# Moving the first norm's modulation from GpSimd to VectorE, and half of two batches' normalisation from ScalarE to GpSimd

**Profiler page.** The page is one execution under the profiler, slowest core; times in us unless marked ns, Lnnn a source line. Parts: engine busy times, 40 slices in busy tenths (PEclk is TensorE's granted clock), DMA queues, the critical chain, the costliest instruction groups (busy, mean ns, idle before and its releaser), DMA issues.

```text
span 194.7 us, 4030 instructions
## 1 busy us (share of the span) xinstructions
PE 166.9 (86%) x1388; PEld 117.2 (60%) x1388; DVE 146.0 (75%) x438; ACT 116.6 (60%) x267; POOL 103.6 (53%) x109
## 2 busy tenths in 40 slices
PE   0688899699799899998989996797786898989794
PEld 0364464464564576587867882143444897889793
DVE  2899969999999679969999985698695634142073
ACT  3186989999979954460689989540432553443200
POOL 5387999819604000393999892000678873573400
PEclk9996999999999999999999999999999999999999
DMA  5978820000000000000322352400126378517656
GB/s 119 380 234 256 268 65 0 0 0 0 0 3 2 0 0 0 5 2 0 111 108 108 113 190 80 162 0 0 30 54 198 100 173 234 129 17 214 221 213 221
DMA packets 15076, 19.51 MB, mean 100 GB/s; under 512 B 2512, under 2 KB 9936, under 8 KB 15056
## 3 DMA queue, kind: packets, MB, share of 16 engines
q1 hardware_dynamic: 13968, 17.94, 28.2%
q0 software_dynamic: 1088, 1.31, 3.6%
HBM read 12.69 MB, written 6.55 MB: 99 GB/s over the span
## 4 chain that ended last, share of the span: by engine, by line
PE 32%; DVE 23%; POOL 15%; issue 14%; ACT 9%; DMA 5%; SPq 0%; POOLq 0%; DVEq 0%; ACTq 0%
DVE conv L1193 14%; PE bank L1090 8%; POOL gate_z L494 8%; PE bank L987 4%; POOL rstd L411 4%; ACT xn L537 3%; ACT xhat L537 3%; PE bank L1109 3%; PE bank L876 2%; DVE st L1167 2%; PE bank L973 2%; PE bank L904 2%; DMA xs<-in_x 2%; PE bank L1074 2%; DMA gate_z<-norm_rows,slot_row 2%
## 5 line engine op out<-in xcount | busy, mean ns | idle before, releaser
L1193 DVE SCALAR_TENSOR_TENSOR conv<-u,vec,conv 128x127 f32<-128x127 f32 (+5 forms) x48 | 42.7, 935 | 1.6 <-ACT conv L630 1.1
L411 POOL TENSOR_TENSOR rstd<-var,minus_half 128x8 f32<-128x8 f32 (+1 forms) x16 | 21.8, 1364 | 22.1 <-DVE var L1175 16.7
L494 POOL DMA_INDIRECT gate_z<-norm_rows,slot_row x16 | 16.9, 1057 | 22.1 <-DVE slot_row L1384 17.6
L761 PE MATMUL bank<-win_t,ident 128*128 128x128 f32 (+1 forms) x86 | 26.8, 445 | 0.0
L761 PEld LDWEIGHTS bank<-win_t,ident 128*128 128x128 f32 x86 | 13.4, 198 | 9.2 <-issue 8.8
L1090 PE MATMUL bank<-gate_z,conv 128*128 128x128 bf16 x288 | 16.6, 219 | 1.7 <-issue 1.7
L876 PE MATMUL bank<-xn_t,win_t 128*128 128x512 f32 x32 | 16.2, 613 | 1.6 <-ACT xn_t L562 1.6
L1090 PEld LDWEIGHTS bank<-gate_z,conv 128*128 128x128 bf16 x288 | 16.1, 98 | 2.2 <-issue 2.2
L1109 PE MATMUL bank<-gate_z,experts 128*128 128x128 f32 x128 | 16.2, 278 | 1.3 <-issue 1.3
L987 PE MATMUL bank<-wout_g,y 128*128 128x128 f32 x128 | 16.3, 281 | 0.7 <-DVE y L1306 0.7
L537 ACT ACTIVATE xhat<-hs,neg_shift,rstd 128x128 f32<-128x128 f32 x28 | 11.5, 483 | 8.6 <-POOL neg_shift L413 8.6
(11 more groups left out here) (211 smaller groups left out, 351.0 us busy)
## 6 DMA issues: line engine op xcount, KB each, us to landing
experts<-in_w SPq DMA_DIRECT2D x48, 128.0 KB, 3.1
norm_rows<-xhat SPq DMA_DIRECT2D x8, 256.0 KB, 2.1
sum_rows<-hs SPq DMA_DIRECT2D x8, 256.0 KB, 2.2
hs<-sum_rows SPq DMA_DIRECT2D x8, 256.0 KB, 5.2
out<-hs SPq DMA_DIRECT2D x7, 256.0 KB, 2.5
xs<-in_x SPq DMA_DIRECT2D x3, 512.0 KB, 6.4
xs<-in_x SPq DMA_DIRECT2D x2, 256.0 KB, 4.0
y<-in_w_mod SPq DMA_DIRECT2D x1, 384.0 KB, 4.6
```

The costliest lines, as they stand in the source:

```text
L411: ins = pool.tensor_tensor(r, var[:, kind, b, j0:j0 + n], minus_half[:, 0:n], ALU.pow)
L494: pool.indirect_dma_start(out=picked[:, t // B, t % B, :], out_offset=None, in_=norm_rows, in_offset=bass.IndirectOffsetOnAxis(ap=slot_row ...
L761: pe.matmul(dest[:, 0:n], ident[:, :], win_t[:, 0:n], start=True, stop=True)
L1193: ins = dve.scalar_tensor_tensor(out=out, in0=seen, scalar=tap, in1=out, op0=ALU.mult, op1=ALU.add)
```

**Timings so far.**

| | before |
|---|---|
| median of the runs | 195.95 us |
| profiled execution, its span | 196.51 us, 194.7 us |
| VectorE (DVE) busy | 146.0 us (75%) |
| ScalarE (ACT) busy | 116.6 us (60%) |
| GpSimd (POOL) busy | 103.6 us (53%) |
| TensorE (PE) busy | 166.9 us (86%) |
| convolution taps (L1193), 48 operations | 42.7 us, mean 935 ns |

**Computes.**

```python
mod = (_silu(c) @ wmod).reshape(4, 6, 1, -1)
sa, ca, ga, sb, cb, gb = (mod[:, i] for i in range(6))   # gates ga, gb are held away from zero
h = _layernorm(x) * (1 + ca) + sa                  # first norm, modulated
# block: second norm, projection, causal convolution, linear scan, gate, projection
xn = _layernorm(h, ln_gamma, ln_beta)
x_part, z = split(xn @ W_in.T)
x_conv = silu(causal_depthwise_conv(x_part, conv_w, conv_b))
# state = state @ A.T + u_t @ Bm.T; out = (xc_t + state @ Cm) * sigmoid(z_t)
x = x + ga * (ys @ W_out.T)
h = _layernorm(x) * (1 + cb) + sb
x = x + gb * experts(h)                            # router, 32 tokens for each of 16 experts
```

**Change tried.** VectorE modulates batches two to four (numbers 1 to 3 in the code), each just ahead of its second statistics, both halves. ScalarE normalises only the first half of the rows of batches three and four; GpSimd normalises the second half with four operations of 128 elements a partition, and tells VectorE through a new semaphore. GpSimd keeps the modulation of the first half of batch one.

```diff
+            def late_norm(b):
+
+                pool.wait_ge(in_x[b], 16)
+                pool.wait_ge(h_ready, H_READY[b - 1][1])
+                for j in range(HALF, STEPS):
+                    ins = pool.tensor_scalar(xhat[:, j, :], xs[:, b, j, :], neg_mean[:, 0, b, j:j + 1],
+                                             rstd[:, 0, b, j:j + 1], ALU.add, ALU.mult)
+                ins.then_inc(xhat_late_ready, 1)
...
-            modulated(0)
+            modulated_first()
             power(0, 1, 0, STEPS, FIRST_VAR[1])
             power(1, 0, 0, STEPS, SECOND_VAR[0])
-            modulated(1)
             power(0, 2, 0, STEPS, FIRST_VAR[2])
             for b in range(1, B):
                 if b == 1:
                     power(0, 3, 0, STEPS, FIRST_VAR[3])
                 power(1, b, 0, STEPS, SECOND_VAR[b])
                 if b + 1 < B:
-                    modulated(b + 1)
+                    late_norm(b + 1)
...
-                    if b + 2 < B:
+                    if b + 2 < B and m == 0:
                         first_norm(b + 2, m)
...
+            def modulated(b):
+
+                dve.wait_ge(mod_ready, b + 1)
+                for hf in range(2):
+                    tiles = slice(hf * HALF, (hf + 1) * HALF)
+                    if b > 1 and hf == 1:
+                        dve.wait_ge(xhat_late_ready, b - 1)
+                    else:
+                        dve.wait_ge(xhat_ready, H_READY[b][hf] if b < 2 else b + 2)
+                    order.after(dve.tensor_tensor(hs[:, b, tiles], xhat[:, tiles, :],
+                                                  scale_a[:, b, :].unsqueeze(1).to_broadcast([P, HALF, D]), ALU.mult))
+                    dve.tensor_tensor(hs[:, b, tiles], hs[:, b, tiles],
+                                      shift_a[:, b, :].unsqueeze(1).to_broadcast([P, HALF, D]), ALU.add
+                                      ).then_inc(h_ready, 1)
+
             for b in range(B):
                 if b == 1:
                     first_moments(3)
                     mean_variance(0, st1, 3)
+                if b > 0:
+                    modulated(b)
                 last = tile_moments(1, lambda j: hs[:, b, j, :], st2, b)
```

More of the change, by code:

```diff
@@ L235, in adaln_block @@
         moments_ready = sem("moments_ready")
+        xhat_late_ready = sem("xhat_late_ready")
         xhat_ready, h_ready, xn_ready = sem("xhat_ready"), sem("h_ready"), sem("xn_ready")
@@ L430, in per_row, with modulated_first @@
                 return table[:, b, 0:D].unsqueeze(1).to_broadcast([P, n, D])
[L432 to L441, removed]
+            def late_norm(b):
[5 more added lines that the diff above has]
+                ins.then_inc(xhat_late_ready, 1)
+            def modulated_first():
+                pool.wait_ge(mod_ready, 1)
+                pool.wait_ge(xhat_ready, 1)
+                tiles = slice(0, HALF)
+                order.after(pool.tensor_tensor(hs[:, 0, tiles], xhat[:, tiles, :], per_row(scale_a, 0, HALF), ALU.mult))
+                pool.tensor_tensor(hs[:, 0, tiles], hs[:, 0, tiles], per_row(shift_a, 0, HALF), ALU.add
+                                   ).then_inc(h_ready, 1)
             def base(n):
```

**Estimate beforehand.** VectorE was taken to bound the kernel from about 28 to 58 us. Batches three and four each gain 4.0 - 2.6 - 1.0 = 0.4 us, 0.8 us in all, giving 195.0 us, range 193.3 to 196.9.

**Outcome.** Faster: a run takes 1.0% less time than it did.

The changed kernel took 195.49 us in the median of ten runs (192.96 to 196.19), beside runs of the kernel before whose median was 196.9 us; the ratio is 0.9898, with a 95% interval of 0.9853 to 0.9943. The ratio is that of the fast runs alone, those within 1.5% of each kernel's fastest (six of ten now, eight of ten before), which is why it is a little lower than the ratio of the two medians. The change is faster, by about 2 us (1.1 to 2.9), or 1%. The profiled execution of the changed kernel took 194.50 us and spans 192.7 us.

A forecast was written before the change was run, and what follows sets the result against it.

The forecast's parts named there:

- the bound: Between about 28 and 58 us VectorE bounds the kernel, through its convolution taps and the second norm's statistics.
- the end of the chain: After the 28 to 58 us stretch all is a chain, so the gain carries to the end: 0.8 us.
- the two large terms: Per batch, batches three and four: 4.0 us gained from GpSimd's modulations leaving the taps, 2.6 us spent modulating on VectorE.
- The collision: GpSimd's four modulation operations beside VectorE's convolution taps cost VectorE 3.9 to 4.1 us a batch.
- VectorE's modulation: The four operations moved to VectorE, at 0.65 us each with the wait, cost it 2.6 us a batch.
- batch two's modulation: On VectorE ahead of batch two's statistics; slack before the taps takes up most of 2.6 us: nothing or a few tenths.
- GpSimd's normalisations: Four new GpSimd operations in each of batches three and four, estimated to cost 1 us a batch.
- its other branch: If GpSimd's normalisations don't disturb the taps at all, the gain is perhaps 2.5 us instead of 0.8.
- taking eight normalisations off ScalarE: ScalarE loses eight normalisations, but it is not what is waited for at 58 us; no gain counted.
- The 0.61 us: Time taken for a VectorE addition of 512 elements a partition, from which its modulation was priced at 2.6 us a batch.
- the two GpSimd operations said to be slowed: GpSimd's modulation beside VectorE's taps: a multiplication of 1.9 us and an addition of 1.27 us, both called slowed.
- The other side: GpSimd's small operations disturb the taps by 4 us a batch: about 201 us; half that, 197.5 us. Chance of slower 0.18.

**Why the prediction was right, with half of the gain.**

**The main cause.** Before, GpSimd multiplied and added the modulation while VectorE ran the convolution taps, and the two held each other up: twelve taps took 12.53 and 12.69 us in two batches, against 8.52 us where GpSimd did next to nothing beside them. With the modulation on VectorE they took 8.65 and 8.75 us. That it is what GpSimd does beside the taps, and not where the modulation stands, was shown with VectorE's program left as changed: when GpSimd did the same normalisation in two long operations that read two tensors, taps went back up to 10.12 us and the kernel was slower than before, ratio 1.0146 (1.008 to 1.0212). In its trace 2.85 us of the loss against the change lie ahead of batch four's variance, and another 1.05 us in TensorE's projections, whose granted clock fell to 0.50. VectorE's modulations are the price, 2.65 us a batch; the saving is 3.9 us a batch; twice the difference is 2.5 us, and 2.50 us is what the trace shows between the first tap and batch four's variance. The measured ratio is 0.9898 (0.9853 to 0.9943), 2 us. The two profiled spans differ by 2.0 us too, as the first tap came 1.03 us later in the changed kernel's execution, by an input that landed later and a lower clock of TensorE, which kernels without the change show as well.

**What holds them up.** The taps read two tensors. Two GpSimd operations of 1.03 and 1.23 us, which read two as well, cost them 1.60 us, and a GpSimd product of eight elements a partition, 0.20 us elsewhere, took 1.00 us beside them. The Trainium skill, "SBUF — State Buffer", section "Who interferes with whom", says that "a DVE instruction with two SBUF inputs contends with a GpSimd instruction that reads SBUF", and that the two share an exclusive lock, so that the second to come waits for the first. The trace agrees that they contend and that either can be the one that waits. The 1.60 us are less than the 2.26 us that the two operations lasted, so a GpSimd operation's recorded length is not the price.

**Right: the bound, and the end of the chain.** The prediction held that VectorE bounds the kernel from 28 to 58 us and that a gain there carries to the end. The chain of waits after the change runs through VectorE from 28.96 to 56.6 us, and the same 2.50 us are found at ScalarE's next rows.

**Right: the two large terms.** The collision was put at 4.0 us a batch and measured 4.0 and 4.2 (12.53 and 12.69 us against 8.52); VectorE's modulation was put at 2.6 us and measured 2.65.

**Right: batch two's modulation costs next to nothing.** The prediction charged it nothing or a few tenths. It stands ahead of the taps, where VectorE had slack. After the change its variance ends at 28.83 us, and the first tap begins at 28.96 us, just after ScalarE has written what the tap needs (28.93 us). Two kernels that left batch two's modulation on GpSimd began their taps no sooner, at 29.19 and 29.21 us. The room is small: in the kernel with GpSimd's two long operations, whose program for VectorE is the same, ScalarE was done at 28.57 us and the first tap waited until VectorE came free at 28.96 us.

**Mis-sized: GpSimd's normalisations.** They had no row, and the prediction put them at 1.0 us a batch, by their share of the elements of the modulations. They cost the taps 0.13 and 0.23 us, though one of them lasted up to 1.47 us. Cost does not go with elements alone: the same normalisations in two long operations that read two tensors cost 1.60 us. That one term, 2.0 us for two batches, left only 0.8 us of gain in the sum; its other branch, 2.5 us if the taps are not disturbed, is what happened. So the predicted 195.0 us, 0.95 us below the 195.95 us of before, has the right sign and half the size. That 195.0 us comes so near to the measured 195.49 us is in part luck: the median of the kernel before was 196.9 us in the runs beside the change, and so the base was too low by about as much as the gain was too small.

**Missed: ScalarE is next in line.** The prediction said that taking eight normalisations off ScalarE does not count, since ScalarE is not waited for at 58 us. That was true of the kernel before: relieving ScalarE alone left the distance from the first tap to batch four's rows at 33.09 us, where it was 33.06. It was no longer true once VectorE was faster. With the modulation moved alone, VectorE was as fast as in the change (27.51 us to batch four's variance), but the chain went over to ScalarE and the rows came after 32.55 us, not 30.56; that kernel's ratio was 0.995 (0.9912 to 0.9987). In the traces some four fifths of the gain at that point need the second part of the change; the measured times, whose intervals overlap, are in keeping with that and do not prove the share.

**Misread, without effect.** The 0.61 us taken for one of VectorE's operations on 512 elements is the part of it that lay on the chain of waits; the whole lasted 0.68 us (median), and read one of its tensors from PSUM. Of the two GpSimd operations said to be slowed, the multiplication was, 1.90 us beside the taps and 1.27 us ahead of them; the addition's 1.27 us are what it takes in both places. The forecast of 195.0 us lies a little below what the sum's 0.8 us gives, 195.15 us.

**The other side did not come.** It had GpSimd's small operations cost as much as the modulations, with 201 us. Long two-input ones came nearest, 199.82 us with the kernel before at 197.29 us beside it.

**What to carry to other kernels.**

When VectorE runs operations with two SBUF inputs, read the same group's time where GpSimd does next to nothing: the difference is what GpSimd's work beside it costs, and here 3.9 us a batch outweighed the 2.65 us of doing the work on VectorE itself. What is left on GpSimd in such a stretch should be short operations with one tensor input (here 0.03 to 0.06 us each), and not wanted soon. Before a freed engine's gain is booked in full, look which engine is next: here ScalarE had only 0.5 us to give until part of its work was moved too.

**What was not expected of the hardware.**

- A GpSimd operation's recorded length is not what it costs its neighbour. Short one-input operations lasted 0.84 to 1.47 us beside the taps and cost VectorE 0.03 to 0.06 us each; long two-input ones lasted 1.03 and 1.23 us and cost 0.80 us each in the mean.
- An idle stretch of TensorE can cost more than the wait. In four of the kernels tried, the first normalised rows of batch four were late, TensorE stood idle for some 1.4 to 1.6 us and then 0.9 us, and the granted clock fell to 0.50 for the projections that followed: four took 3.03 to 3.56 us in place of 1.98 us. That makes 1.4 us of the 2.4 us or so by which the kernel with less work on ScalarE was slower than before. In the kernel with eight short two-input operations on GpSimd, TensorE's two idle stretches were of 0.91 us each, and the clock stayed at 1.00. The length of the idle stretches alone does not decide: ahead of the first tap the changed kernel's clock fell to 0.50 after stretches of 0.75 and 1.37 us, and the kernel with GpSimd's two long operations stayed at 1.00 there after 1.32 and 1.37 us.
